# Combine stage: pairs of batches, eight gathered rows ahead, the product one batch behind in four banks

## Chip, core and metric

The kernel runs on one core of one Trainium2 chip. The metric is the device time of one execution in microseconds (us). A core has five engines that run side by side and meet through semaphores: TensorE (PE in the profile, its weight loads as PEld), VectorE (DVE), ScalarE (ACT), GpSimd (POOL) and SyncE (SP), which here only issues transfers.

## The reference, cut to what matters

The reference is a two-layer block over 128 batches of 128 rows of 256 features: attention, a mixture of eight experts, then a second attention that picks delays by correlation in the frequency domain, then a ternary feed-forward. The stage that the change touches ends the expert layer and begins the second attention:

```python
comb = jnp.where(kept[:, None], eout[flat], t)          # a row of the expert's output
out = (comb * factor[:, None]).reshape(B, S, D)
...
x = x + jnp.tanh(g_ffn[0]) * _L0_ffn_ref(_layernorm(x, axis=-1), ...)
...
q = (_layernorm(x) @ Wq + bq);  k = (ctx @ Wk + bk)
qf = jnp.fft.rfft(qt);  kf = jnp.fft.rfft(kt)
c = qf.real * kf.real + 1j * -(qf.imag * kf.imag)
corr = jnp.fft.irfft(c, n=Lq)
mean_value = jnp.mean(corr, axis=(1, 2))                # only this mean is used
```

Since only the mean over heads and channels is used, the kernel needs one number for each batch and frequency: the sum over features of (transformed row times a fixed 256 x 257 matrix) times (transformed context).

## The kernel before, in words

`build` runs the stages one after the other, each ended by a barrier of all engines. The change is in `combine_and_correlate` (L1312 to L1599 of the profile's line numbers), behind a preparation block that it does not touch (from L1334), and ahead of `pick_delays`, which reads the finished array `K.spec`. All 128 batches live in SBUF in `K.xres`, 256 columns each.

For each batch b the stage does this:

- **VectorE** `name_row` copies 128 row numbers into `at` (L1526). **GpSimd** `gather` (L1439) then fetches those rows of the experts' output from memory into `eo`, by an indirect transfer of 128 rows of 1 KB; four are ahead (`AHEAD`).
- **ScalarE** `weigh` scales the gathered rows into `u` (L1499). **VectorE** `update` adds them to `xres` (L1531), `stats` and `aggregate` (L1539, L1547) give mean and variance.
- **GpSimd** `deviation` makes 1/sqrt(variance + eps) in two instructions, `ve` (L1448) and `rs` (L1452).
- **VectorE** `normalise` writes the normalised rows `xh` (L1553).
- **TensorE** `spectra` transforms the context, `cb`, one matmul of 256 columns (L1469), and the rows, `xb`, two matmuls of 128 columns (L1476). **ScalarE** copies both out of PSUM, into `cf` (L1513) and `xfT` (L1517). `product` (L1485, L1486) multiplies `xfT` by the fixed matrix `gm` in two fp32 matmuls of 257 columns and closes with a bf16 matmul of three rows (`brow`).
- **VectorE** `reduce` multiplies the product by `cf` and sums it into `pc` (L1561), and `keep_sum` puts that sum into its column of `spec` (L1566).
- **SyncE** loads the context of batch b+2 into one of two buffers, once the transform of batch b is through (L1429).

An fp32 matmul is two passes on TensorE, and each pass has its own weight load: one matmul of the code is two MATMUL records of the trace.

The order of the work is written out by hand, one program for each engine: each is a loop over batches with waits on semaphores, and an engine does its program strictly in order. Batches 0 to 3 and the last 4 are unrolled, and the rest is a loop with four batches in its body (`quads`; `steps` for TensorE and SyncE). TensorE's program for batch b is: context transform of b, product of b-1, row transform of b. VectorE's is: name b+4, update b+1, reduce b-2, normalise b, stats b+1, keep sum of b-2, aggregate b+1. ScalarE's is: weigh b+2, `cf` of b, `xfT` of b. GpSimd's is: deviation of b+1, gather of b+4. There is one `xfT`, so ScalarE's copy of b waits for the product of b-1 (`act.wait_ge(gmm, b)`), and two each of `u`, `cf`, `xh` and the product's banks `gb`.

Of the kernel before, what the change touches and what calls it, by code (L numbers as in the profile page):

```python
# [15 lines left out]
P = 128  # L16
# [1295 lines left out]
def combine_and_correlate(nc, ctx, K):  # L1312
# [88 lines left out]
    AHEAD = 4  # L1401
# [3 lines left out]
    u = sb("u", [P, 2, D])  # L1405
# [7 lines left out]
    st, mv, ve, rs = sb("st", [P, 6]), sb("mv", [P, 2, 2]), sb("ve", [P, 1]), sb("rs", [P, 2])  # L1413
    xb, cb, gb = banks[0:2], banks[2:4], banks[4:6]
# [7 lines left out]
    with nc.Block() as block:  # L1422
# [10 lines left out]
        def _(pool):  # L1433
            def gather(b, r):
                pool.wait_ge(ats, b + 1)
# [7 lines left out]
            def deviation(b, p):  # L1443
                if not first(b, 1):
                    pool.wait_ge(rss, b)
                pool.wait_ge(mvs, b + 1)
                pool.sem_inc(K.passed, 1)
                pool.tensor_scalar(ve[:, :], mv[:, p, 1:2], LN_EPS, 1.0, ALU.add, ALU.mult).then_inc(ves, 1)  # L1448
                pool.wait_ge(ves, b + 1)
                if not first(b, 2):  # L1450
                    pool.wait_ge(xhs, b - 1)
                pool.tensor_tensor(rs[:, p:p + 1], ve[:, :], K.half[:, :], ALU.pow).then_inc(rss, 1)  # L1452

            for r in range(AHEAD):
                gather(r, r)
            deviation(0, 0)
            for b, r, h in quads(pool, n):
                if not last(b, n, 1):
                    deviation(b + 1, (r + 1) % 2)
                if not last(b, n, AHEAD):  # L1460
                    gather(b + AHEAD, r)

        @block.tensor
        def _(pe):
            def spectra(b, p, h):
# [4 lines left out]
                if not first(b, 1):  # L1470
                    product(b - 1, 1 - p)
# [8 lines left out]
            def product(b, p):  # L1480
                pe.wait_ge(xfs, b + 1)
                if not first(b, 2):
                    pe.wait_ge(prods, b - 1)
                for c in range(DC):
                    pe.matmul(gb[p][:, 0:DX], xfT[:, c * P:(c + 1) * P], gm[:, c, :], start=c == 0, stop=False)  # L1485
                pe.matmul(gb[p][:, 0:DX], dc[:, :], brow[:, :], start=False, stop=True).then_inc(gmm, 1)  # L1486

            for b, p, h in steps(pe, n):
                spectra(b, p, h)
            product(n - 1, 1)  # L1490

        @block.scalar
        def _(act):
            def weigh(b, r, h):

                act.wait_ge(got[r], 16 * h + 16)
                if not first(b, 2):
                    act.wait_ge(xs, b - 1)
                act.activation(u[:, r % 2, :], eo[:, r, :], ACT.Identity, bias=shift[:, bass.ds(b, 1)],  # L1499
# [4 lines left out]
            weigh(0, 0, 0)  # L1504
            weigh(1, 1, 0)
            for b, r, h in quads(act, n):
                p = r % 2
                if not last(b, n, 2):
                    weigh(b + 2, (r + 2) % AHEAD, h + (r + 2) // AHEAD)
                act.wait_ge(cfmm, b + 1)  # L1510
                if not first(b, 2):
                    act.wait_ge(prods, b - 1)
                act.activation(cf[:, p, 0:D], cb[p][:, 0:D], ACT.Copy).then_inc(cfs, 1)  # L1513
                act.wait_ge(xfmm, b + 1)
                if not first(b, 1):
                    act.wait_ge(gmm, b)
                act.activation(xfT[:, :], xb[p][:, 0:D], ACT.Copy).then_inc(xfs, 1)  # L1517

        @block.vector
        def _(dve):  # L1520
# [3 lines left out]
            def name_row(b, r):  # L1524
# [738 lines left out]
```

## Time and profile before

| | us |
|---|---|
| three runs, lowest, median, highest | 3506.92, 3514.03, 3515.98 |
| profiled execution, its own time | 3505.04 |
| span of its trace | 3503.1 |
| the stage's first gather to its last TensorE instruction | 2367.9 to 2693.6 |
| mean granted clock of TensorE over the span | 0.947 |

The trace is of one execution. Its span begins with the first instruction and ends with the last; the 1.9 us between span and time lie around it. Times in the trace count from the span's start. A row of the timeline gives start, duration, engine, line of the code, operation, what is written and what is read, and in brackets how long the engine was idle before and what ended that. A duration includes the way through the engine, so two instructions on one engine overlap in the rows, and what an engine can repeat is read from start to start.

### The profile page before, as it was taken

The numbers are of one execution on the slowest core, as the hardware profiler recorded it, in microseconds if no ns is written. First come the engines' busy times: TensorE is split into PE (matmuls) and PEld (weight loads), VectorE is DVE, ScalarE is ACT, GpSimd is POOL, SyncE is SP. The second block draws the span as 40 slices with busy tenths as digits, with TensorE's granted clock in tenths as the row PEclk, the third lists the DMA queues.
The fourth block names the chain that finished last, engine by engine and source line by source line (L and its number), as shares of the span: only waits on it lengthen the run. The fifth ranks groups of instructions, "written<-read, shape, count | busy, mean of one in ns | idle before, by whom it ended". The sixth has DMA issues, their size and how long they took to land. (4 is left out here: it accounts for less than half of the span.)

```text
span 3503.1 us, 92581 instructions
## 1 busy us (share of the span) xinstructions
PE 3002.4 (86%) x28905; PEld 2103.8 (60%) x29070; DVE 2298.8 (66%) x5092; ACT 1757.8 (50%) x3413; POOL 1077.3 (31%) x1990
## 2 busy tenths in 40 slices
PE   3999999999999811399999999988997997999998
PEld 2766767667777611166666666655664894555554
DVE  3888888889888788322222222226775337999997
ACT  1666666666666535322222222214553337888886
POOL 2222222222222147500111011007774902333333
PEclk8999999999999956699999999989998999999999
DMA  3455554455554323412222222113332552323332
GB/s 98 131 140 136 140 135 130 132 140 139 137 140 136 81 67 117 117 49 73 73 73 65 55 75 52 50 39 101 106 106 80 140 148 73 90 85 90 90 88 62
DMA packets 429002, 348.60 MB, mean 100 GB/s; under 512 B 197459, under 2 KB 404310, under 8 KB 428886
## 3 DMA queue, kind: packets, MB, share of 16 engines
q1 hardware_dynamic: 356342, 244.19, 26.9%
q10 hardware_dynamic: 56448, 54.54, 4.6%
q0 software_dynamic: 16096, 48.25, 4.4%
q8 instruction: 82, 1.34, 0.2%
q14 instruction: 34, 0.28, 0.0%
HBM read 164.73 MB, written 142.77 MB: 88 GB/s over the span
## 5 line engine op out<-in xcount | busy, mean ns | idle before, releaser
L1245 PE MATMUL d_hb<-d_tT,d_w 128*128 128x512 bf16 x1820 | 453.0, 384 | 145.1 <-DMA d_tT<-parts 109.0
L1303 DVE SCALAR_TENSOR_TENSOR d_hT<-d_hb,d_hT 128x512 bf16<-128x512 f32 x320 | 221.3, 691 | 540.6 <-ACT d_hT L1283 540.6
L1283 ACT ACTIVATE d_hT<-d_hb 128x512 bf16<-128x512 f32 x320 | 191.0, 597 | 546.9 <-PE d_hb L1245 546.9
L1257 PE MATMUL d_yb<-d_w,d_hT 128*128 128x256 bf16 x3840 | 458.4, 273 | 0.0
L1257 PEld LDWEIGHTS d_yb<-d_w,d_hT 128*128 128x128 bf16 x3840 | 375.8, 98 | 94.9 <-issue 0.5
L1245 PEld LDWEIGHTS d_hb<-d_tT,d_w 128*128 128x128 bf16 x1920 | 186.1, 99 | 331.3 <-issue 135.4
L758 DVE TENSOR_REDUCE a_negm<-a_s 128x8 f32<-128x1024 f32 x256 | 311.8, 1218 | 9.5 <-PE a_s L513 9.0
L669 ACT ACTIVATE a_pT<-a_st,a_maddT 128x1024 f32<-128x1024 f32 x256 | 285.2, 1114 | 18.6 <-PE a_st L527 17.6
L1867 PE MATMUL h_bank<-h_xT,h_wf 128*128 128x512 bf16 x960 | 249.9, 380 | 26.4 <-DMA h_xT<-parts 16.3
L1879 PE MATMUL h_bank<-h_wp,h_hT 128*128 128x256 bf16 x2048 | 265.1, 273 | 0.7 <-DVE h_hT L2088 0.7
L483 POOL TENSOR_SCALAR a_ve<-a_mv 128x1 f32<-128x1 f32 x128 | 24.3, 190 | 778.3 <-DVE a_mv L753 778.3
L1879 PEld LDWEIGHTS h_bank<-h_wp,h_hT 128*128 128x128 bf16 x2048 | 200.3, 98 | 78.1 <-DVE h_hT L2088 1.0
L2088 DVE SCALAR_TENSOR_TENSOR h_hT<-h_hf,h_lnw,h_hT 128x512 bf16<-128x512 f32 x256 | 205.1, 811 | 46.6 <-ACT h_hT L1952 46.5
L790 DVE RECIPROCAL a_coT<-a_pv 128x256 f32<-128x256 f32 x128 | 224.3, 1752 | 14.5 <-PE a_pv L572 11.6
L1439 POOL DMA_INDIRECT e_eo<-eout,e_at x128 | 129.6, 1012 | 266.8 <-DVE e_at L1526 230.2
L1225 POOL CAST d_w<-d_staging 128x2048 bf16<-128x2048 f32 x14 | 26.4, 1884 | 579.2 <-PE d_yb L1257 536.9
L1952 ACT ACTIVATE h_hT<-h_hf,h_lnw 128x512 bf16<-128x512 f32 x256 | 184.8, 722 | 14.9
L715 ACT ACTIVATE a_stg<-a_qk,a_bias 128x256 bf16<-128x256 f32 x256 | 107.2, 470 | 154.7 <-PE a_qk L597 154.7
L2003 POOL TENSOR_TENSOR h_osb<-h_osb,h_gu 128x256 f32<-128x256 f32 x128 | 116.9, 933 | 215.5 <-DVE h_osb L2122 215.5
L1867 PEld LDWEIGHTS h_bank<-h_xT,h_wf 128*128 128x128 bf16 x1024 | 95.3, 100 | 135.4 <-issue 46.8
L540 PE MATMUL a_o<-a_wvT,a_xT 128*128 128x256 bf16 x768 | 109.1, 280 | 73.3 <-DVE xres L745 73.2
L568 PE MATMUL a_pv<-a_pT,a_vz 128*32 128x128 f32 x4096 | 165.8, 281 | 0.0
(291 smaller groups left out, 6473.4 us busy)
## 6 DMA issues: line engine op xcount, KB each, us to landing
stacked<-a_stg SPq DMA_DIRECT2D x256, 128.0 KB
a_qst<-stacked SPq DMA_DIRECT2D x128, 192.0 KB
a_kst<-stacked SPq DMA_DIRECT2D x128, 192.0 KB
parts<-a_zeros SPq DMA_DIRECT2D x128, 160.0 KB
eout<-d_ys ACTq DMA_DIRECT2D x40, 512.0 KB
xres<-x SPq DMA_DIRECT2D x128, 128.0 KB
a_cin<-ctx SPq DMA_DIRECT2D x128, 128.0 KB
stacked<-a_stg ACTq DMA_DIRECT2D x128, 128.0 KB, 2.3
```

The source lines that it names most:

```text
L568: pe.matmul(pvbank[32 * i:32 * i + 32, u * P:(u + 1) * P], vz[:, buf, h, :], pT[:, u, tt, i, :], start=tt == 0, stop=tt == 1)
L669: act.activation(pT[:, u].rearrange("p t i k -> p (t i k)"), stbank[:, :], ACT.Exp, bias=maddT[:, bass.ds(b, 1)]).then_inc(exps, 1)
L758: dve.tensor_reduce(negm[:, :, u * half:(u + 1) * half], sbank[:, :].rearrange("p (t i k) -> p t i k", t=2, i=half), AX.X, ALU.max, negate ...
L790: dve.reciprocal(coT[:, :], pvbank[:, D:2 * D]).then_inc(rds, 1)
L1245: mm = pe.matmul(bank[:, 0:G], w1[:, ep, wp, c * FF + f * P:c * FF + (f + 1) * P], tT[:, p, tp, c, :], start=k == 0, stop=k == 5)
L1257: mm = pe.matmul(yb[s][:, 0:D], hT[:, f % RING, hp, s * P:(s + 1) * P], w2[:, ep, wp, f * D:(f + 1) * D], start=f == 0 and hp == 0 and wp ...
L1283: act.activation(hT[:, f % RING, 0, :], hb[f % 2][:, 0:G], ACT.Relu).then_inc(hh, 1)
L1303: dve.scalar_tensor_tensor(hT[:, f % RING, 1, :], hb[f % 2][:, 0:G], 0.0, hT[:, f % RING, 0, :], ALU.max, ALU.subtract).then_inc(hl, 1)
L1867: mm = pe.matmul(hb[f % 2][:, :], wf[:, c, f * P:(f + 1) * P], xT[:, p, part, c, :], start=k == 0, stop=k == 3)
L1879: mm = pe.matmul(y_of(p, s), hT[:, f % RH, part, s * P:(s + 1) * P], wp[:, f, :], start=f == 0 and part == 0 and s % 2 == 0, stop=f == FC ...
L1952: act.activation(hT[:, f % RH, 0, :], hf[:, f, :], ACT.Copy, scale=lnw[:, f:f + 1]).then_inc(hh, 1)
L2088: dve.scalar_tensor_tensor(hT[:, f % RH, 1, :], hf[:, f, :], lnw[:, f:f + 1], hT[:, f % RH, 0, :], ALU.mult, ALU.subtract).then_inc(hl, 1)
```

## The change

The four engines' programs of the stage's main block are rewritten; the work on each batch stays what it was.

- Eight gathered rows are ahead instead of four; `u` and `cf` have four buffers instead of two, `xfT` two instead of one, the product's banks `gb` four instead of two.
- TensorE's program for batch b is now: context transform of b, row transform of b, product of b-1. Within the product the bf16 matmul of three rows comes first, ahead of the wait for `xfT`.
- VectorE, GpSimd and the sums work on pairs of batches: row numbers of two batches in one copy, one `ve` and one `rs` instruction for two batches, two reductions side by side and one copy for both sums. The reductions of a pair stand two pairs back instead of two batches back, ahead of the normalisation of the pair.
- ScalarE weighs four batches ahead instead of two.
- VectorE, ScalarE and GpSimd loop over eight batches at a time (`octets`), TensorE over four (`quads`).

```diff
-    AHEAD = 4
+    AHEAD = 8
...
-    u = sb("u", [P, 2, D])
+    u = sb("u", [P, 4, D])
...
-    xfT = sb("xfT", [P, DC * P])
-    cf = sb("cf", [P, 2, DX])
-    prod = sb("prod", [P, DX])
-    pc = sb("pc", [P, 1])
+    xfT = sb("xfT", [P, 2, DC * P])
+    cf = sb("cf", [P, 4, DX])
+    prod = sb("prod", [P, 2, DX])
+    pc = sb("pc", [P, 2])
...
-    xb, cb, gb = banks[0:2], banks[2:4], banks[4:6]
+    xb, cb, gb = banks[0:2], banks[2:4], banks[4:8]
...
+            def deviations(b, pr):
                 if not first(b, 1):
+                    pool.wait_ge(rss, pr)
+                pool.wait_ge(mvs, b + 2)
                 pool.sem_inc(K.passed, 1)
+                pool.tensor_scalar(ve[:, :], mv[:, :, 1], LN_EPS, 1.0, ALU.add, ALU.mult).then_inc(ves, 1)
+                pool.wait_ge(ves, pr + 1)
+                if not first(b, 1):
+                    pool.wait_ge(xhs, b)
+                pool.tensor_tensor(rs[:, :], ve[:, :], half2, ALU.pow).then_inc(rss, 1)
 
             for r in range(AHEAD):
+                gather(r, r, r // 2)
+            deviations(0, 0)
+            for b, r, h in octets(pool, n):
+                if r % 2:
+                    continue
+                pr = 4 * h + r // 2
+                if not last(b, n, 2):
+                    deviations(b + 2, pr + 1)
                 if not last(b, n, AHEAD):
+                    gather(b + AHEAD, r, pr + AHEAD // 2)
+                    gather(b + AHEAD + 1, r + 1, pr + AHEAD // 2)
...
+            def product(b, p, k):
+                if not first(b, 4):
+                    pe.wait_ge(prods, b - 3)
+                pe.matmul(gb[k][:, 0:DX], dc[:, :], brow[:, :], start=True, stop=False)
                 pe.wait_ge(xfs, b + 1)
                 for c in range(DC):
+                    mm = pe.matmul(gb[k][:, 0:DX], xfT[:, p, c * P:(c + 1) * P], gm[:, c, :], start=False,
+                                   stop=c == DC - 1)
+                mm.then_inc(gmm, 1)
+
+            for b, r, h in quads(pe, n):
+                p = r % 2
+                context_spectrum(b, p, 2 * h + r // 2)
+                row_spectrum(b, p)
+                if not first(b, 1):
+                    product(b - 1, 1 - p, (r - 1) % 4)
+            product(n - 1, 1, 3)
...
+                if not last(b, n, 4):
+                    weigh(b + 4, (r + 4) % AHEAD, h + (r + 4) // AHEAD)
                 act.wait_ge(cfmm, b + 1)
+                if not first(b, 4):
+                    act.wait_ge(prods, b - 3)
+                act.activation(cf[:, r % 4, 0:D], cb[p][:, 0:D], ACT.Copy).then_inc(cfs, 1)
+                act.wait_ge(xfmm, b + 1)
                 if not first(b, 2):
+                    act.wait_ge(gmm, b - 1)
+                act.activation(xfT[:, p, :], xb[p][:, 0:D], ACT.Copy).then_inc(xfs, 1)
...
+            for b, r, h in octets(dve, n):
+                if r % 2:
+                    continue
+                pr = 4 * h + r // 2
+                k = (r + 2) % 4
                 if not last(b, n, AHEAD):
+                    name_rows(b + AHEAD, r)
+                if not last(b, n, 2):
+                    update(b + 2, k)
+                if not first(b, 4):
+                    reduce(b - 4, 0, r % 4, pr - 2)
+                    reduce(b - 3, 1, r % 4 + 1, pr - 2)
+                normalise(b, 0, pr)
+                if not last(b, n, 2):
+                    stats(b + 2, 0)
+                    update(b + 3, k + 1)
+                normalise(b + 1, 1, pr)
+                if not last(b, n, 2):
+                    stats(b + 3, 1)
+                    aggregate(b + 2, 0)
+                if not last(b, n, 2):
+                    aggregate(b + 3, 1)
+                if not first(b, 4):
+                    keep_sums(b - 4)
```

How the change moves the instructions is shown at two places. The first is TensorE's loop over batches, before, from one context transform to the next (`e_cin` is the context, `e_xh` the normalised rows, `e_xfT` their transform, `e_gm` the fixed matrix, `e_brow` the three rows in bf16):

```order
L1469 MATMUL e_bank<-e_cin,e_dft 128x256
L1485 MATMUL e_bank<-e_gm,e_xfT 128x257 x2
L1486 MATMUL e_bank<-e_brow,e_dc 128x257
L1472 REGISTER_ALU
L1476 MATMUL e_bank<-e_dft,e_xh 128x128 x2
L1469 MATMUL e_bank<-e_cin,e_dft 128x256
```

The same place of TensorE's loop with the change:

```order
L1475 MATMUL e_bank<-e_cin,e_dft 128x256
L1478 REGISTER_ALU
L1482 MATMUL e_bank<-e_dft,e_xh 128x128 x2
L1488 REGISTER_ALU
L1489 MATMUL e_bank<-e_brow,e_dc 128x257
L1492 MATMUL e_bank<-e_gm,e_xfT 128x257 x2
L1475 MATMUL e_bank<-e_cin,e_dft 128x256
```

The row transform of a batch stood between two products and now stands ahead of the product of the batch before; between the row transform of a batch and the product that reads it there was one context transform, and now there are also a whole product and the next row transform.

The second place is VectorE's loop. Before, one batch (`e_at` the row numbers, `e_prod` and `e_pc` the reduction and its sum):

```order
L1526 COPY e_at<-read 128x1
L1530 REGISTER_ALU
L1531 ISA
L1531 SCALAR_TENSOR_TENSOR xres<-xres,e_grow,e_u 128x256
L1561 ISA e_prod,e_pc<-e_bank,e_cf 128x257
L1561 ISA e_pc 128x1
L1553 TENSOR_SCALAR e_xh<-xres,e_mv,e_rs 128x256
L1539 BN_STATS e_st<-xres 128x6
L1566 ISA
L1566 COPY spec<-e_pc 128x1
L1547 BN_AGGR e_mv<-e_st 128x2
```

With the change, the part of a pair from its reductions on:

```order
L1573 ISA e_prod,e_pc<-e_bank,e_cf 128x257
L1573 ISA e_pc 128x1
L1573 ISA e_prod,e_pc<-e_bank,e_cf 128x257
L1573 ISA e_pc 128x1
L1561 REGISTER_ALU
L1564 TENSOR_SCALAR e_xh<-xres,e_mv,e_rs 128x256
L1551 BN_STATS e_st<-xres 128x6
L1543 ISA
L1543 SCALAR_TENSOR_TENSOR xres<-xres,e_grow,e_u 128x256
L1564 TENSOR_SCALAR e_xh<-xres,e_mv,e_rs 128x256
L1551 BN_STATS e_st<-xres 128x6
L1558 BN_AGGR e_mv<-e_st 128x2 x2
```

Both reductions of a pair now stand ahead of both normalisations, and the two aggregations stand together behind the second statistics.

## Rows read from the trace of the kernel before

**Rows 1.** Windows view: length, busy of PE, PEld, DVE, ACT, POOL; granted clock, DMA share, GB/s.

```profile
2400.00:2450.00 50.00, 49.17 (x224) 30.93 (x224) 38.71 (x165) 25.10 (x61) 38.22 (x62) 1.00 0.36 105
```

**Rows 2.** Waits, 2400 to 2680 us: who waited for whom, total us, times, longest.

```profile
ACT e_u L1499 <- DMA e_eo<-eout,e_at: 78.3, 111, 2.9
...
PEld e_bank L1485 <- ACT e_xfT L1517: 51.2, 114, 1.4
```

**Rows 3.** Timeline, one batch of the stage: TensorE, and ScalarE's copy of the row transform.

```profile
2499.84 0.71 PE L1476 MATMUL e_bank<-e_dft,e_xh 128*128 128x128 f32 x4
...
2500.39 0.60 PE L1469 MATMUL e_bank<-e_cin,e_dft 128*128 128x256 f32 x2
...
2500.59 0.38 ACT L1517 ACTIVATE e_xfT<-e_bank 128x256 f32<-128x256 f32 x1 [0.80 <-PE e_bank L1476]
...
2501.02 1.14 PE L1485 MATMUL e_bank<-e_gm,e_xfT 128*128 128x257 f32 x4
...
2502.09 0.28 PE L1486 MATMUL e_bank<-e_brow,e_dc 3*128 3x257 bf16 x1
...
2502.30 0.71 PE L1476 MATMUL e_bank<-e_dft,e_xh 128*128 128x128 f32 x4
```

**Rows 4.** Timeline, TensorE, one batch of the later stage `delayed_values`.

```profile
2852.62 0.61 PE L1778 MATMUL g_bank<-g_ci,g_cin 128*128 128x128 f32 x4
2853.07 1.03 PE L1768 MATMUL g_bank<-g_wvo,g_aT 128*128 128x256 f32 x4
2853.93 0.61 PE L1778 MATMUL g_bank<-g_ci,g_cin 128*128 128x128 f32 x4
```

**Rows 5.** Timeline, TensorE in `cross_attention`: three bf16 rows ahead of fp32 matmuls.

```profile
1006.64 0.28 PE L614 MATMUL a_o<-a_brow,a_ones 3*128 3x256 bf16 x1
1006.85 1.13 PE L616 MATMUL a_o<-a_woT,a_coT 128*128 128x256 f32 x4
```

**Rows 6.** Timeline, VectorE in the combine stage, one batch without waits.

```profile
2502.37 0.15 DVE L1526 COPY e_at<-read 128x1 uint32 x1 [0.34 <-issue]
...
2502.64 0.48 DVE L1531 SCALAR_TENSOR_TENSOR xres<-xres,e_grow,e_u 128x256 f32 x1
...
2503.04 0.42 DVE L1561 CUSTOM_DVE_ANT_0 e_prod<-e_bank,e_cf 128x257 f32<-128x257 f32 x1
...
2503.39 0.08 DVE L1561 DVE_READ_ACCUMULATOR2_ANT e_pc<- 128x1 f32 x1
2503.39 0.41 DVE L1553 TENSOR_SCALAR e_xh<-xres,e_mv,e_rs 128x256 f32 x1
...
2503.71 0.42 DVE L1539 BATCH_NORM_STATS2 e_st<-xres 128x6 f32 x1
2504.05 0.14 DVE L1566 COPY spec<-e_pc 128x1 f32 x1
2504.31 0.18 DVE L1547 BATCH_NORM_AGGREGATE e_mv<-e_st 128x2 f32<-128x6 f32 x1
...
2504.44 0.15 DVE L1526 COPY e_at<-read 128x1 uint32 x1
```

**Rows 7.** Timeline, GpSimd in the combine stage.

```profile
2503.39 0.99 POOL L1439 DMA_INDIRECT e_eo<-eout,e_at  x1 [0.28 <-issue]
...
2504.69 0.19 POOL L1448 TENSOR_SCALAR e_ve<-e_mv 128x1 f32<-128x1 f32 x1 [0.32 <-DVE e_mv L1547]
...
2504.97 0.56 POOL L1452 TENSOR_TENSOR e_rs<-e_ve,half 128x1 f32<-128x1 f32 x1
```

**Rows 8.** Tile view: instruction, durations ns minimum/median/maximum; `rs` of four values.

```profile
L1989 POOL TENSOR_TENSOR h_rs<-h_ve,half x32: 1006/1402/1403, 2896.8 to 3436.3; 128x4 f32<-128x4 f32 x32
```

**Rows 9.** Timeline, start of the combine stage.

```profile
2367.94 1.04 POOL L1439 DMA_INDIRECT e_eo<-eout,e_at  x1 [230.19 <-DVE e_at L1526]
...
2374.28 0.42 DVE L1553 TENSOR_SCALAR e_xh<-xres,e_mv,e_rs 128x256 f32<-128x256 f32 x1 [0.74 <-POOL e_rs L1452]
```

**Rows 10.** Transfers: output and input, issues, KB each, median us to landing.

```profile
g_cin<-ctx SPq DMA_DIRECT2D x128, 128.0 KB, 2.3
```

More of the change, by code:

```diff
@@ L1433, in _, with gather @@
         def _(pool):
-            def gather(b, r):
-                pool.wait_ge(ats, b + 1)
+            half2 = K.half[:, 0:1].broadcast_to([P, 2])
+            def gather(b, r, pr):
+                pool.wait_ge(ats, pr + 1)
                 if not first(b, AHEAD):
@@ L1469, in spectra, with row_spectrum @@
                 pe.matmul(cb[p][:, 0:D], dft[:, :], cin[:, p, :], start=True, stop=True).then_inc(cfmm, 1)
-                if not first(b, 1):
-                    product(b - 1, 1 - p)
+            def row_spectrum(b, p):
                 pe.wait_ge(xhs, b + 1)
@@ L1503, in _ @@
             act.wait_ge(preset, 2)
-            weigh(0, 0, 0)
-            weigh(1, 1, 0)
-            for b, r, h in quads(act, n):
+            for r in range(4):
+                weigh(r, r, 0)
+            for b, r, h in octets(act, n):
                 p = r % 2
-                if not last(b, n, 2):
-                    weigh(b + 2, (r + 2) % AHEAD, h + (r + 2) // AHEAD)
+                if not last(b, n, 4):
+                    weigh(b + 4, (r + 4) % AHEAD, h + (r + 4) // AHEAD)
                 act.wait_ge(cfmm, b + 1)
+                if not first(b, 4):
+                    act.wait_ge(prods, b - 3)
+                act.activation(cf[:, r % 4, 0:D], cb[p][:, 0:D], ACT.Copy).then_inc(cfs, 1)
+                act.wait_ge(xfmm, b + 1)
                 if not first(b, 2):
[L1512 to L1517, printed above, removed]
+                    act.wait_ge(gmm, b - 1)
+                act.activation(xfT[:, p, :], xb[p][:, 0:D], ACT.Copy).then_inc(xfs, 1)
         @block.vector
@@ L1574, in _ @@
                                      ).then_inc(factors, 1)
[L1575 to L1576 removed]
+            for r in range(0, AHEAD, 2):
+                name_rows(r, r)
             dve.wait_ge(factors, 2)
[L1578 to L1599 removed]
+            for p in range(2):
+                update(p, p)
+                stats(p, p)
+            for p in range(2):
+                aggregate(p, p)
+            for b, r, h in octets(dve, n):
[3 more added lines that the diff above has]
+                k = (r + 2) % 4
+                if not last(b, n, AHEAD):
+                    name_rows(b + AHEAD, r)
[14 more added lines that the diff above has]
+                    aggregate(b + 3, 1)
+                if not first(b, 4):
+                    keep_sums(b - 4)
+            for b in (n - 4, n - 2):
+                reduce(b, 0, b % 4, b // 2)
+                reduce(b + 1, 1, b % 4 + 1, b // 2)
+                keep_sums(b)
+            dve.wait_ge(ps, n // 2)
 def pick_delays(nc, ctx, K):
```

94 lines of the change are left out of this document (24 added, 70 removed).

## The prediction, made before the changed kernel was run

> **What bounds the kernel now.** I read the busy shares by window first, then the waits of the stage, then the timeline of single batches. The change touches one stage, so the question is what sets its pace. In the window from 2400 to 2450 us TensorE is busy 49.17 of 50 us at a granted clock of 1.00 (2.4 GHz), VectorE 38.71, GpSimd 38.22, ScalarE 25.10 [rows 1]. But a busy TensorE need not be a full one. The list of waits has 114 of the product for ScalarE's copy `xfT`, 51.2 us in 280 us [rows 2]. That is the idle time of the weight loads, which run ahead of the passes; what the passes lose is read from the timeline [rows 3]: row transform at 2499.84, context transform at 2500.39, ScalarE's copy of the row transform 2500.59 to 2500.97, product at 2501.02, bf16 matmul at 2502.09, next row transform at 2502.30. The period is 2.46 us a batch, and 128 of them are 315 us, all of the stage but its start. The largest wait of all, 78.3 us of ScalarE for gathered rows [rows 2], is not on that ring: `xfT` starts when the row transform is through.
>
> What in the 2.46 us is no work? Four passes of 256 columns take 0.86 us, from 2853.07 to 2853.93, and four of 128 take 0.45 us where the weights were loaded ahead [rows 4]. So:
> - The context transform (two passes of 256) should last 0.43 us; the product starts 0.63 us after it. **0.20 us is the wait for ScalarE's copy.**
> - The product (four passes, about 0.86) lasts 1.07 us to the bf16 matmul. The row transform lasts 0.55 us, not 0.45, behind the bf16 matmul. I read the 0.10 as a weight load that nothing covers, and the product, which starts after a wait, pays it too; then 0.11 us is left for the change from fp32 to bf16.
> - The bf16 matmul lasts 0.21 us [rows 3].
>
> Together 0.55 + 0.63 + 1.07 + 0.21 = 2.46.
>
> **TensorE's new ring.** Between the row transform of a batch and its product there now stand a bf16 matmul, a whole product, a context transform and another row transform. The copy (0.38 us plus 0.04 and 0.05 on either side [rows 3]) is covered by more than 2 us of these. The same instructions are left, and one change to bf16 and back for each batch: context transform 0.43, row transform 0.45, change 0.11, bf16 matmul 0.21, uncovered load 0.10, product 0.86. Sum **2.16 us**. The bf16 matmul ahead of fp32 ones is in the trace in another stage: 1006.64 to 1006.85, again 0.21 us [rows 5]. The saving is 0.30 us a batch, **38.4 us** for 128.
> The lower end of the saving: the change to bf16 now comes behind passes of 128 columns, which no row shows next to a 257-column matmul; if it cost as much again, 0.11 more, the saving is 0.19 us, 24.3 us in all. The upper end: if it were covered altogether, 0.41 us, 52.5 us. I take the row's value for the same change of type.
> The uncovered load is 0.10 of the 0.30. [Rows 4] show four 128-column loads and four 256-column passes in 1.31 us, the sum of the passes, so loads do run under fp32 matmuls. The Trainium skill, "TensorE: Matmul & The Clock Gate", section "The mechanism", says that a weight load overlaps matmuls in flight only when its row group differs; every load here uses all rows. By that rule each load would be bare wherever it stands, only the 0.20 would go, and the gain would be 25.6 us ahead of the start's cost. The trace disagrees with it.
>
> **VectorE, which now has to keep up,** may take 4.32 us for a pair. From start to start [rows 6]: row numbers to update 0.27, update to reduction 0.40, reduction to normalise 0.35, normalise to stats 0.32, stats to next 0.34, a 128x1 copy to aggregate 0.26, aggregate to row numbers 0.13. A pair is 0.27 + 0.40 + 0.43 (reduction to its read, and 0.08 for the read) + 0.35 + 0.32 + 0.34 + 0.40 + 0.32 + 0.34 + 0.26 + 0.26 + 0.13 = 3.82, and a turn of the loop, whose 0.34 us of idle stands in the first of [rows 6], comes once in four pairs: **3.9 us**. One copy of row numbers and one of sums are gone for each pair. Cover: 0.4 us a pair. The durations of the same rows sum to 4.3 us for a pair (4.4 with the loop); they overlap by 0.08 each: normalise starts at 2503.39 for 0.41 us, stats at 2503.71.
> The Trainium skill, "VectorE: DVE Perf Modes", section "The DRAIN you can't avoid", says that the next instruction waits until the pipe is empty. By that rule the pair takes 4.4 us, VectorE sets the pace at 2.20 us, and the result is a rival below. The starts in the rows speak against it.
> A new wait: both reductions stand ahead of both normalisations, and the second reads the product of b-3, which TensorE ends 1.28 us (0.11 + 0.21 + 0.10 + 0.86) after the row transform of b-2. Then 0.4 later normalise b starts, is ready 0.4 after that, at about 2.1, and is needed at 3.85 (two periods less 0.45). The second of the pair is ready at 3.2 for 6.0. What is queued behind that wait (statistics of the next pair, then GpSimd, then its normalisation) has 1.0 us to spare: aggregates end at 3.9, `ve` and `rs` at 4.9 to 5.0, normalise of the next pair is due at 6.0.
>
> **GpSimd** for a pair: `ve` 0.28, `rs` of two values, idle 0.28, two gathers. One value takes 0.56 [rows 7], four take 1.01 to 1.40 [rows 8]; an estimate for two, a third of the way, is 0.71 to 0.84. A gather takes 0.99 and 0.28 of idle ahead of it [rows 7], 1.27. Sum 0.28 + 0.71 + 2 x 1.27 + 0.1 = 3.6, or 3.8 us, under 4.32. ScalarE has 25.10/50 x 2.46 = 1.24 us of work in a batch [rows 1]. Its waits for gathered rows go, as a gather now has over 8 us, and they were worth nothing.
>
> **The start.** GpSimd issues all gathers ahead of the first deviation, and there are eight now: the last starts at 2367.94 + 7 x 1.27 = 2376.8 and ends at 2377.9; then 0.1 of idle, `ve` 0.28, `rs` 0.71 to 0.84 and 0.05, so the first normalise comes at 2379.1 instead of 2374.28 [rows 9]. That is **+4.8 us** in which TensorE has nothing to do, between 4.5 and 5.5. At the end nothing changes: one product, one reduction, one copy.
>
> **Sum.** -38.4 + 4.8 = **-33.6 us**. The profiled execution, 3505.0 us (span 3503.1), would be 3471.4. It is 9.0 below the median of the runs shown, 3514.0; taken from that, the forecast is **3480.4 us**. What a measurement of this kernel can tell from no change is about 0.3%, 10.5 us.
>
> **Rivals.**
> - *VectorE or GpSimd sets the pace.* The cover is 0.4 us a pair by rows of one batch, and the reduction waits for more semaphores now. For it: both were busy 0.77 of a slower period. Against: the counts and the starts. With 4.4 us a pair, 2.20 a batch: 0.26 x 128 - 4.8 = 28.5 saved, 3485.5; with 4.6, 2.30: 0.16 x 128 - 4.8 = 15.7, 3498.3.
> - *Only the wait goes, not the load* (or the change of type costs 0.1 more at its new place): 0.20 x 128 - 4.8 = 20.8 saved, 3493.2. For it: the bf16 matmul has 0.10 us around it whose cause no row names. Against: [rows 4].
> - *The context's load ends on the other side.* SyncE loads context b+2 when the transform of b is through; there are two buffers as before. At 2.46 us the load had 2 x 2.46 - 0.43 = 4.49 us and nobody waited; at 2.16 it has 3.89. A load of that size lands in 2.3 us in a later stage [rows 10], but there without gathers beside it, and these now come in twos. The rows bound it by 2.3 and 4.49. It decides from 3.89 on; at 4.49 TensorE's period is 2.46 again, and the start makes it 4.8 slower, 3518.8; if two gathers push it to 4.8, the period is 2.62, 0.16 x 128 + 4.8 = 25 slower, 3539. Against: 2.3 is far below 3.89.
> - *The change does not do what it says*: the copy of `xfT` comes late because ScalarE, which does its program in order, waits in `weigh` for a gather. It would take a gather later than 8 us; before it had about two periods and was late by 0.7 us a batch (78.3 us over 111 [rows 2]). Then the wait stays, 3519.
>
> **Chances.** Forecast 0.72 (its own range 3468 to 3492); VectorE or GpSimd 0.12; the load or the change of type 0.08; context load 0.05, of which 0.03 slower by more than 0.3%; change without effect 0.03, of which 0.01 slower. Faster by over 0.3%: 0.92, counting all of the first three. Within 0.3%: 0.04. Slower: 0.04. The range takes in the dearer switch and most of VectorE's case above, and a cheaper switch and a median like the profiled execution below: 3468 to 3500.
>
> **What would show it.** Row transforms 2.16 us apart (2.14 to 2.18); no wait of the product for `xfT`; the bf16 matmul 0.56 after the row transform or so; VectorE idle about 0.4 us a pair, mostly ahead of the second reduction, released by TensorE; first normalise near 2379.1; no wait for gathered rows once the stage runs. I am wrong if the period is above 2.25: then the engine that TensorE's row transform or VectorE's reduction waits for says which rival holds, and if the context transform waits for a transfer it is the third.

## The result and the profile after

The changed kernel takes **3473.5 us** (median of 4 runs, 3472.6 to 3474.7) against 3512.7 for the kernel before on the same chip (4 runs, 3506.9 to 3516.0): ratio 0.989, 95% interval 0.9873 to 0.9908, or 39.2 us less by the medians. Measured once more, in five rounds, it was 3471.6 against 3504.9: ratio 0.9895 (0.9877 to 0.9913), 33.3 us. The forecast was 3480.4 with 33.6 us saved.

The profiled execution is 3472.6 us, its span 3471.0 at a mean clock of 0.946. The windows view, columns as in [rows 1]:

```profile
2400.00:2450.00 50.00, 50.00 (x257) 40.64 (x256) 41.09 (x164) 29.43 (x70) 35.20 (x48) 1.00 0.43 124
```

TensorE runs 257 counted instructions instead of 224 in the same 50 us, at the same clock; VectorE and ScalarE are busier because more batches pass, GpSimd less because one `ve` and one `rs` serve two batches. The timeline of TensorE over one batch, with ScalarE's copy of the row transform, against [rows 3]:

```profile
2501.32 0.59 PE L1475 MATMUL e_bank<-e_cin,e_dft 128*128 128x256 f32 x2
...
2501.54 0.63 PEld L1482 LDWEIGHTS e_bank<-e_dft,e_xh 128*128 128x128 f32 x4
2501.76 0.61 PE L1482 MATMUL e_bank<-e_dft,e_xh 128*128 128x128 f32 x4
...
2502.29 0.09 PEld L1489 LDWEIGHTS e_bank<-e_brow,e_dc 3*128 3x128 bf16 x1
2502.30 0.28 PE L1489 MATMUL e_bank<-e_brow,e_dc 3*128 3x257 bf16 x1
...
2502.40 0.38 ACT L1529 ACTIVATE e_xfT<-e_bank 128x256 f32<-128x256 f32 x1
...
2502.50 0.73 PEld L1492 LDWEIGHTS e_bank<-e_gm,e_xfT 128*128 128x128 f32 x4
2502.50 1.14 PE L1492 MATMUL e_bank<-e_gm,e_xfT 128*128 128x257 f32 x4
...
2503.48 0.59 PE L1475 MATMUL e_bank<-e_cin,e_dft 128*128 128x256 f32 x2
```

From start to start: context transform 0.44, row transform 0.54, bf16 matmul 0.20, product 0.98. The sum of these rounded steps is 2.16; of the stage's 127 intervals between row transforms 125 are 2.15. The weight loads (PEld) of the row transform start 0.22 us ahead of its first matmul, under the matmuls before; those of the bf16 matmul and of the product start with it. The copy ends at 2502.78 and is first read by the product after 2504, so nothing waits for it. The waits from 2400 to 2640 us, the first five:

```profile
ACT e_cf L1525 <- PE e_bank L1475: 77.0, 98, 0.8
POOL e_ve L1450 <- DVE e_mv L1558: 34.8, 53, 1.0
DVE e_prod L1573 <- PE e_bank L1492: 24.0, 53, 0.7
POOL e_eo L1441 <- issue: 22.9, 87, 0.3
...
ACT e_cf L1525 <- DVE e_pc L1573: 11.7, 14, 0.8
```

Both large waits of [rows 2] are gone. All engines but TensorE now wait for their turn, and no row of the list has TensorE or its weight loads as the one who waits. Nothing waits for the context either: its load landed 2.3 us after its issue in the median and 3.7 at most, and the prediction had 3.89 for it. The start, against [rows 9]:

```profile
2370.46 1.04 POOL L1441 DMA_INDIRECT e_eo<-eout,e_at  x1 [227.08 <-DVE e_at L1538]
...
2379.53 0.96 POOL L1441 DMA_INDIRECT e_eo<-eout,e_at  x1 [0.30 <-issue]
...
2381.61 0.41 DVE L1564 TENSOR_SCALAR e_xh<-xres,e_mv,e_rs 128x256 f32<-128x256 f32 x1 [4.01 <-POOL e_rs L1454]
```

From the first gather to the first normalise it is 11.15 us, before 6.34. TensorE starts the stage at a granted clock of 0.50 (1.2 GHz) in both kernels, after 4.81 us of idle before and 9.91 after, and the clock is 1.00 from 2378.8 us before and from 2387.3 after. The first product in either trace, before and then after, has rows of nearly twice the 1.14 us of later ones:

```profile
2376.61 1.92 PE L1485 MATMUL e_bank<-e_gm,e_xfT 128*128 128x257 f32 x4
```

```profile
2385.26 2.08 PE L1492 MATMUL e_bank<-e_gm,e_xfT 128*128 128x257 f32 x4
```

(The stage itself begins 2.5 us later; earlier stages, which are the same code, took so much longer in this execution.)

The stage's account, in the two profiled executions: from the first gather to the end of TensorE's last matmul it took 325.7 us and takes 289.5, **36.2 less**. From the first row transform to the last, 127 intervals, it was 316.3 and is 274.7, 41.6 less:

- 125 intervals at the usual 2.46 and 2.15 (0.309 between them): 38.6.
- The first two intervals, at the low clock: 4.04 + 2.46 before, 1.87 + 3.68 after, as the first product now stands in the second of them: 1.0.
- Three long intervals that the kernel before has later, 2.84, 3.14 and 3.40: 2.0. In the first, ScalarE's `weigh` had waited 1.70 us for gathered rows and its copy `xfT`, next in its program, came late. The other two come behind 2.83 us in which GpSimd stood still ahead of a gather:

```profile
2396.39 0.60 ACT L1499 ACTIVATE e_u<-e_eo,e_shift,wexp 128x256 f32<-128x256 f32 x1 [1.70 <-DMA e_eo<-eout,e_at]
...
2648.34 0.99 POOL L1439 DMA_INDIRECT e_eo<-eout,e_at  x1 [2.83 <-issue]
```

GpSimd stands still for 2.01 us in the changed kernel too (at 2612.3), but with eight rows ahead no interval there is longer. The start costs 4.8 and the end 0.6.

### The profile page after: what moved, and what is told of

It reads as the page before. It is cut to its first block and busy times, and to the rows that moved or that the text cites. A ratio compares the mean times of both kernels' runs of the same rounds, so it can differ in the third digit from the quotient of the medians.

```text
span 3471.0 us, 91917 instructions
## 1 busy us (share of the span) xinstructions
PE 2969.3 (86%) x28905; PEld 2134.4 (61%) x29070; DVE 2286.4 (66%) x4964; ACT 1762.1 (51%) x3413; POOL 1033.9 (30%) x1862
```

## The experiments

Two theories were to be told apart. **Mine:** the gain is TensorE's ring, made shorter by the order on it; the pairs and the further reduction give VectorE and GpSimd room. **The rival:** the order alone does it, or the eight gathers do, and the rest is ballast. "Period" below is the mean distance of row transforms over the stage, 2.49 before (2.46 is the usual one) and 2.16 after (2.15 the usual one). No run keeps the pairs and the eight gathers and goes back to TensorE's old order; that TensorE's wait for `xfT` would stay then is read from [rows 3], where nothing but TensorE and ScalarE stands in it.

**1. The order alone**, on the kernel before: the product behind the row transform, `xfT` twice.

```diff
-                if not first(b, 1):
-                    product(b - 1, 1 - p)
                 pe.wait_ge(xhs, b + 1)
...
                 mm.then_inc(xfmm, 1)
+                if not first(b, 1):
+                    product(b - 1, 1 - p)
```

> The kernel before, with TensorE's new order alone (context transform of b, row transform of b, product of b-1) and two buffers of xfT; reductions, single batches, four gathers and two product banks stay. Theory (the order needs the reductions to stand further back): VectorE reduces b-2 ahead of normalise b, and the product of b-2 now ends just before the context transform of b. From that end to the row transform of b stand 0.06 + 0.35 (reduction to normalise) + 0.41 + 0.05 = 0.87 us instead of the 0.43 of the context transform, and the first load is bare (0.10): period 0.87 + 0.10 + 0.45 + 0.11 + 0.21 + 0.10 + 0.86 = 2.70 us, so about 31 us slower than before, with the row transform waiting for xh. Rival (the order is all that the change needs): period 2.15, 38 us faster.

3535.8 us against 3502.9, ratio 1.0088 (1.0070 to 1.0105): slower, period 2.73 (2.65 the usual one). The timeline of one batch shows the ring through the reduction:

```profile
2501.88 0.28 PE L1486 MATMUL e_bank<-e_brow,e_dc 3*128 3x257 bf16 x1
...
2502.19 0.43 DVE L1561 CUSTOM_DVE_ANT_0 e_prod<-e_bank,e_cf 128x257 f32<-128x257 f32 x1 [0.51 <-PE e_bank L1486]
...
2502.54 0.41 DVE L1553 TENSOR_SCALAR e_xh<-xres,e_mv,e_rs 128x256 f32 x1
...
2503.01 0.71 PE L1474 MATMUL e_bank<-e_dft,e_xh 128*128 128x128 f32 x4 [0.22 <-DVE e_xh L1553]
```

VectorE does its program in order. Its reduction waits for the product that just ended, the normalisation is queued behind it, and TensorE waits for that: a new wait in the place of the old one. So the reductions must go further back.

**2. Order, and reductions three batches back** (`gb` and `cf` four times), still one batch at a time and four gathers.

```diff
-                if not first(b, 2):
-                    reduce(b - 2, p)
+                if not first(b, 3):
+                    reduce(b - 3, (r + 1) % 4)
```

> The same, with the reductions three batches back, four product banks and four cf buffers, but no pairs and four gathers. Theory (TensorE is free now, and GpSimd's single steps are next): GpSimd needs per batch gather to ve 1.10, ve to rs 0.28, rs to gather 0.85 = 2.23 us at least, more where ve is slow; VectorE 2.09. Period 2.23 to 2.35, 14 to 29 us faster than before, no cost at the start, GpSimd or VectorE without idle. Rival (pairing is worth nothing): period 2.15 and 39 us faster.

3504.1 against 3502.9, ratio 0.9999 (0.9989 to 1.0009), period 2.47: **nothing gained, and I had expected 2.23 to 2.35.** The waits from 2420 to 2600:

```profile
ACT e_u L1499 <- DMA e_eo<-eout,e_at: 96.5, 73, 1.7
PEld e_bank L1474 <- DVE e_xh L1553: 32.5, 73, 0.7
...
DVE xres L1531 <- ACT e_u L1499: 21.7, 52, 0.7
POOL e_ve L1448 <- DVE e_mv L1547: 18.8, 54, 0.6
```

They form a ring. The timeline follows one of them:

```profile
2499.61 0.99 POOL L1439 DMA_INDIRECT e_eo<-eout,e_at  x1 [0.18 <-POOL e_rs L1452]
...
2502.64 0.60 ACT L1499 ACTIVATE e_u<-e_eo,e_shift,wexp 128x256 f32<-128x256 f32 x1 [1.15 <-DMA e_eo<-eout,e_at]
...
2503.57 0.48 DVE L1531 SCALAR_TENSOR_TENSOR xres<-xres,e_grow,e_u 128x256 f32 x1
...
2505.24 0.18 DVE L1547 BATCH_NORM_AGGREGATE e_mv<-e_st 128x2 f32<-128x6 f32 x1
...
2505.62 0.19 POOL L1448 TENSOR_SCALAR e_ve<-e_mv 128x1 f32<-128x1 f32 x1 [0.36 <-DVE e_mv L1547]
...
2506.74 1.00 POOL L1439 DMA_INDIRECT e_eo<-eout,e_at  x1 [0.29 <-POOL e_rs L1452]
```

A gather (2499.61), its weighed rows, their update, aggregate and `ve`, and behind `rs` the next gather of this ring: 7.13 us for three batches, or 2.38 a batch; other turns are longer, up to 7.9. GpSimd issues its gather behind a deviation that needs the update, and with four rows ahead the update needs a gather three batches old.

**3. The same with eight gathers** (`AHEAD = 8`, loops by `octets`).

```diff
-    AHEAD = 4
+    AHEAD = 8
...
-            for b, r, h in quads(pool, n):
+            for b, r, h in octets(pool, n):
```

> e_single with eight gathers ahead instead of four (single batches, the first deviation behind all eight gathers). e_single ran at 2.46 us a batch and not at 2.23 to 2.35, although neither VectorE nor GpSimd was without idle. Theory (a ring of three batches through the gather: gather of b+4 at 2499.61, weighed at 2502.64, its update at 2503.57, aggregate 2505.24, ve 2505.62, next gather but two 2506.74, 7.13 to 7.4 us for three batches; it was just covered before, and takes the place of the wait for xfT): with eight ahead the ring spans seven batches and is gone, the period falls to GpSimd's 2.23 to 2.3, less 4.8 us at the start (here one batch needs fewer aggregates, so 4 to 5): 16 to 25 us faster than the kernel before. Rival (GpSimd alone held e_single at 2.46): no change, 4 us slower than the kernel before.

3503.0 against 3507.8, ratio 0.9984 (0.9975 to 0.9993): 5 us, where 16 to 25 were expected. The waits for gathered rows are gone, yet the period is 2.43. Two groups of the timeline, one batch after another, show what is left:

```profile
2503.71 0.48 DVE L1531 SCALAR_TENSOR_TENSOR xres<-xres,e_grow,e_u 128x256 f32 x1
2503.76 0.48 POOL L1448 TENSOR_SCALAR e_ve<-e_mv 128x1 f32<-128x1 f32 x1
2504.33 0.56 POOL L1452 TENSOR_TENSOR e_rs<-e_ve,half 128x1 f32<-128x1 f32 x1
2504.93 0.41 DVE L1553 TENSOR_SCALAR e_xh<-xres,e_mv,e_rs 128x256 f32 x1 [0.39 <-POOL e_rs L1452]
...
2506.23 0.51 DVE L1531 SCALAR_TENSOR_TENSOR xres<-xres,e_grow,e_u 128x256 f32 x1
2506.28 0.19 POOL L1448 TENSOR_SCALAR e_ve<-e_mv 128x1 f32<-128x1 f32 x1
```

GpSimd's `ve` lasts 0.19 or, in 47 of 74 cases from 2420 to 2600, 0.40 to 0.48 in most; in run 2 it was over 0.25 only 5 times of 128, so this bound is not the one of run 2. The period is 2.26 about the short ones and 2.50 to 2.52 about the long. GpSimd now sets the pace: it waits for VectorE's statistics in 9 batches only, and VectorE waits for its `rs` in 47.

Both `ve` shown start 0.05 us behind an update. In the trace's nanoseconds, those that start up to 46 ns behind it take 0.19, and the update takes up to 0.507 instead of 0.485; the 73 of the stage that take over 0.25 all start 51 ns or more behind it and end 0.05 us after its end. So one is held off by the other, and which one it is hangs on which comes first.

**4. Is it the update that makes `ve` long?** The same kernel with `u` in PSUM (the banks come from `xb` and `cb`, one each instead of two).

```diff
-    u = sb("u", [P, 2, D])
...
-    xb, cb, gb = banks[0:2], banks[2:4], banks[4:8]
+    xb, cb, u, gb = banks[0], banks[1], banks[2:4], banks[4:8]
```

> e_single8 with the weighed rows u in PSUM instead of SBUF, so that VectorE's update has one input from SBUF and not two (to make room, the context and row transforms have one bank each instead of two). In e_single8 the period is 2.26 us where GpSimd's ve takes 0.19, and 2.50 where it takes 0.41 to 0.48, which is when it starts 0.05 us behind an update and ends with it (update 2503.71 to 2504.19, ve 2503.76 to 2504.24); 47 of 74 ve are such. Theory (an update with two SBUF inputs keeps GpSimd from reading SBUF until it ends; pairs help because ve then stands behind the aggregates): all ve take 0.19, the period is 2.26 throughout instead of 2.43 on average, and the kernel is 18 to 24 us faster than e_single8, some 26 faster than the kernel before. Rival (ve is slow for another reason, such as its own wait or any VectorE instruction beside it): ve as long as before, and the same time as e_single8 within 4 us.

3482.2 against 3507.7, ratio 0.9923 (0.9911 to 0.9935), period 2.27. The tile view of `ve` in this kernel (least, median, most ns), then its timeline:

```profile
L1447 POOL TENSOR_SCALAR e_ve<-e_mv x128: 185/190/192, 2378.8 to 2666.7; 128x1 f32<-128x1 f32 x128
```

```profile
2502.33 0.48 DVE L1530 SCALAR_TENSOR_TENSOR xres<-xres,e_grow,e_bank 128x256 f32 x1
2502.46 0.19 POOL L1447 TENSOR_SCALAR e_ve<-e_mv 128x1 f32<-128x1 f32 x1
```

`ve` still runs beside the update, 78 times of 128 from 50 ns or more behind its start, and is never long. So the blocking needs the update's second input in SBUF. The Trainium skill, "SBUF — State Buffer", section "Who interferes with whom", says that a VectorE instruction with two SBUF inputs contends with a GpSimd instruction that reads SBUF, and that the one that issues first blocks the other; the traces agree (up to 0.48 with both in SBUF, 0.19 with one in PSUM). `rs`, which also reads SBUF, took up to 0.73 in run 3 and 0.575 at most here. The changed kernel gets there in another way: its one `ve` for two batches comes behind two aggregates, and is 0.19 in the median (187 to 468 ns over 64).

**5. Eight gathers alone**, on the kernel before.

```diff
-    AHEAD = 4
+    AHEAD = 8
...
-            for b, r, h in quads(pool, n):
+            for b, r, h in octets(pool, n):
```

> The kernel before with eight gathers ahead and nothing else. Theory (TensorE waits for ScalarE's copy in every batch, and the waits for gathers stand beside that): period stays 2.46, ScalarE's 78 us of waits for gathers are gone, some 4 to 5 us slower for the start. Rival (the gather ring had a share in the 2.46): period below 2.44.

One run, 3505.5 against a median of 3507.8, where 4 to 5 us more were expected; one run can't tell these apart. In the trace the stage took 328.2 us, 2.5 more than before: the first normalise comes 10.9 us after the first gather, 4.5 later, and the 127 intervals (2.46 the usual one) add up to 314.4 instead of 316.3. There is no wait for gathered rows from 2400 to 2680. So the 78.3 us of waiting in [rows 2] were worth 2 us at most, next to nothing, as the prediction said. That holds for the kernel before only: run 2 shows the same wait as the bound, once the `xfT` wait is gone.

**6. The changed kernel with four gathers.**

```diff
-    AHEAD = 8
+    AHEAD = 4
...
-                    gather(b + AHEAD, r, pr + AHEAD // 2)
-                    gather(b + AHEAD + 1, r + 1, pr + AHEAD // 2)
+                    gather(b + AHEAD, r % AHEAD, pr + AHEAD // 2)
+                    gather(b + AHEAD + 1, r % AHEAD + 1, pr + AHEAD // 2)
```

> The changed kernel with four gathered rows ahead instead of eight; pairs, banks and order stay. Theory (with pairs the gather of b+4 stands behind the deviation of b+2 and ahead of the update of b+4, a ring of one pair): landing 3.2, weigh 0.65, from the update to the second aggregate 3.34, GpSimd's two instructions 1.1, idle 0.28 = 8.6 us a pair, period 4.3 us, some 270 us slower than the changed kernel. Rival (eight are only a cushion, as the waits for gathers in the kernel before were worth nothing): period below 2.3.

One run, 3719.8 us, 248 above the changed kernel; period 4.20. The timeline:

```profile
2502.53 0.98 POOL L1441 DMA_INDIRECT e_eo<-eout,e_at  x1 [0.30 <-issue]
...
2504.20 0.60 ACT L1511 ACTIVATE e_u<-e_eo,e_shift,wexp 128x256 f32<-128x256 f32 x1 [6.11 <-DMA e_eo<-eout,e_at]
...
2504.99 0.48 DVE L1543 SCALAR_TENSOR_TENSOR xres<-xres,e_grow,e_u 128x256 f32 x1 [4.41 <-ACT e_u L1511]
...
2508.51 0.19 POOL L1450 TENSOR_SCALAR e_ve<-e_mv 128x2 f32<-128x2 f32 x1 [5.00 <-DVE e_mv L1558]
```

Each pair goes through the whole chain gather, row, update, statistics, `ve`, gather: 8.3 to 8.8 us for two batches. TensorE has gaps, and its granted clock was 0.85 here from 2420 to 2600 us against 1.00. Pairs without eight rows ahead are the slowest kernel of all.

**7. The bf16 matmul last again**, as before, in the changed kernel.

```diff
-                pe.matmul(gb[k][:, 0:DX], dc[:, :], brow[:, :], start=True, stop=False)
...
+                pe.matmul(gb[k][:, 0:DX], dc[:, :], brow[:, :], start=False, stop=True).then_inc(gmm, 1)
```

> The changed kernel with the bf16 matmul of three rows at the end of the product again, behind the fp32 ones. Theory (each change of type costs the same wherever it stands): bf16 matmul 1.07 after the product's start, next context transform 0.21 to its first load, which is now the bare one; period 2.15 as in the changed kernel. Rival (moving it ahead of the wait gained something, or its place behind 128-column passes matters): period 2.05 or 2.25.

One run, 3465.5 us, period 2.17 (2.16 the usual one), against 2.16 (2.15) in the changed kernel:

```profile
2501.23 1.03 PE L1491 MATMUL e_bank<-e_gm,e_xfT 128*128 128x257 f32 x4
...
2502.19 0.28 PE L1493 MATMUL e_bank<-e_brow,e_dc 3*128 3x257 bf16 x1
...
2502.40 0.70 PE L1475 MATMUL e_bank<-e_cin,e_dft 128*128 128x256 f32 x2
```

Where the small matmul stands made no difference here, as the product did not wait for its input; one change of type each way is paid at either place.

**8. Without the bf16 matmul**, to shorten TensorE's ring and see who is next. The kernel leaves out the three rows' part of the sums.

```diff
-                pe.matmul(gb[k][:, 0:DX], dc[:, :], brow[:, :], start=True, stop=False)
```

> The changed kernel with the bf16 matmul of three rows left out (the bias part of the product is missing from the sums). It takes 0.42 us from TensorE's period, which leaves 0.43 + 0.45 + 0.86 = 1.74. Theory (VectorE needs 3.9 us for a pair and is next): period 1.95 to 2.0, VectorE with next to no idle, about 22 us faster than the changed kernel. Rivals: GpSimd at 3.6 to 3.8 a pair is the slower one only where rs takes 0.9, then GpSimd has no idle and VectorE some; if another ring binds first (context load, 2 x 1.74 - 0.43 = 3.05 us) the context transform waits for a transfer.

One run, 3441.5 us, period 1.93. The windows view:

```profile
2420.00:2600.00 180.00, 171.59 (x924) 142.47 (x923) 163.83 (x649) 118.63 (x277) 143.79 (x185) 1.00 0.44 135
```

TensorE is no longer at 180 of 180, and its weight loads wait for `xh`. A pair takes 2 x 1.93 = 3.86 us on VectorE. Not all of this is VectorE's own: it was idle for 16.2 of the 180 us, of them 5.9 in 23 waits for `rs`, so GpSimd has a share in this pace. A pair without a wait and without a turn of the loop, from the update at 2502.47 to the one at 2506.11, takes 3.64 us. I had expected a period of 1.95 to 2.0 and 22 us less than the changed kernel; the stage took 259.2 us, 30.3 less. Two things are settled: the cover that I gave VectorE (4.32 less 3.9) was there, and a pair does not take the 4.4 us of the rule on draining. The bf16 matmul with its changes costs 2.153 - 1.746 = 0.41 us a batch (1.746 is the shortest period, TensorE without a wait), against my 0.11 + 0.21 + 0.10.

**9 and 10. The changed kernel again, and its start mended:** the first deviations are issued behind the fifth gather instead of the eighth.

```diff
-            for r in range(AHEAD):
+            for r in range(5):
                 gather(r, r, r // 2)
             deviations(0, 0)
+            for r in range(5, AHEAD):
+                gather(r, r, r // 2)
```

> The changed kernel once more, beside the kernel before on the same chip, as the base for the kernels of this call. Theory: the stage itself gives 36 us (the difference of the two traces from the stage's first gather to TensorE's last end); what the medians showed beyond that is the spread between executions of the attention stage. So 34 to 40 us faster, about 3473. If the other stages gain too, two traces will show it there.

> The changed kernel with GpSimd's first deviation behind the fifth gather instead of the eighth. Theory (the eight gathers ahead of the first deviation cost 4.8 us at the start): the aggregates of batches 0 and 1 are there 6.65 us after the first gather starts, so the first normalise comes 7.8 us after it instead of 11.15, the third normalise at about 12.7, still in time, and the whole is 3.3 us faster than the changed kernel; period 2.15 as before. Rival (GpSimd, late with the gathers of 5 to 7, holds up the second pair and gives it back): gain 0 to 1 us.

3471.6, ratio 0.9895 (0.9877 to 0.9913), 33.3 us less by the medians where 34 to 40 were expected, and 3464.6, ratio 0.9874 (0.9856 to 0.9892). First gather to first normalise is 7.5 us instead of 11.15, so 3.65 us are shown in the trace; the medians differ by 7.0, and what is above 3.65 is no more than the two intervals leave open.

**11 and 12. TensorE in pairs too:** four transforms, two bf16 matmuls, then eight fp32 passes, so that there is one change of type for two batches; `xfT` four and `cf` eight times, reductions at the end of VectorE's pair, the start as in run 10. Run 12 has four `xh` buffers besides.

```diff
-                if not first(b, 1):
-                    product(b - 1, 1 - p, (r - 1) % 4)
+                if p and not first(b, 2):
+                    k = (r - 3) % 4
+                    product_start(b - 3, k)
+                    product_start(b - 2, k + 1)
+                    product(b - 3, k)
+                    product(b - 2, k + 1)
```

> A version meant to beat both: first deviation behind the fifth gather; TensorE in pairs too (context and row transforms of two batches, then both bf16 matmuls, then the fp32 products of the two batches before), reductions at the end of VectorE's pair, four buffers of xfT, eight of cf. TensorE for a pair: 4 transforms 1.76, one change 0.11, two bf16 matmuls 0.21 + 0.11, one bare load 0.10, products 1.72 = 4.0 us, a period of 2.0; VectorE needs 3.9. Theory (one change of type less in two batches is worth 0.15 us a batch): period 2.0 to 2.05, 13 to 19 us faster than the changed kernel, and 3 more from the start. Rival (VectorE and GpSimd are too close and the rings lock): period 2.15 or more.

> e_pair_pe with four buffers of xh instead of two. e_pair_pe ran at 2.07 us where TensorE's own work is 2.0: the row transform waits for xh in 32 of 86 batches, behind the turn of VectorE's loop. Theory (VectorE is at 3.9 to 4.0 us a pair and only the unevenness reaches TensorE): period 2.00 to 2.04, 4 to 9 us faster than e_pair_pe. Rival (VectorE's mean pace is the bound): 2.07 as before, no change.

3457.9, ratio 0.9857 (0.9836 to 0.9877), period 2.07 where 2.00 to 2.05 was expected, and 13.7 us under the changed kernel where 16 to 22 were: from 2420 to 2600 the row transform waited 32 times, 10.1 us in all, for `xh`, whose two buffers it frees late. With four buffers: 3453.5 against 3507.8, ratio **0.9846** (0.9833 to 0.9860), period 2.04, waits 14 times, 3.8 us. Against run 11, 4 to 9 us less were expected, and by the ratios it is 3.9. The intervals of the two ratios overlap, so what the four buffers are worth is shown in the waits and the period, not in the whole time. Either is some 50 us under the kernel before. TensorE's timeline in run 12:

```profile
2502.36 0.61 PE L1484 MATMUL e_bank<-e_dft,e_xh 128*128 128x128 f32 x4
2502.89 0.39 PE L1491 MATMUL e_bank<-e_brow,e_dc 3*128 3x257 bf16 x2
2503.21 2.00 PE L1496 MATMUL e_bank<-e_gm,e_xfT 128*128 128x257 f32 x8
2505.06 0.59 PE L1477 MATMUL e_bank<-e_cin,e_dft 128*128 128x256 f32 x2
```

From the first bf16 matmul to the fp32 ones it is 0.32 us, with one of them 0.20. So the second costs 0.12 us, and the rest of the 0.20 is paid once for both.

**What the runs say together.** The rival falls: the order alone costs 31 us (by its ratio), eight gathers alone change nothing. The parts one after another, in microseconds against the kernel before: order +31; with reductions further back 0; with eight gathers -5; with pairs (the changed kernel) -33 to -39. In place of the pairs, `u` in PSUM gives -25 (run 4). Each part takes away the wait that the one before it uncovered, and the gain comes with the last.

## Why the prediction was right, and where it was not

- **The ring of TensorE.** Predicted 2.16 a batch, measured 2.15, and 2.16 in the mean. The terms: product 0.98 (0.86 + 0.10 predicted), context transform 0.44 (0.43), bf16 0.20 (0.21), row transform 0.54 (0.45 + 0.11). The change of type behind 128 columns costs what it cost behind 256.
- **The weight load.** I charged one bare load, 0.10, and held that the rest are hidden, against the sentence of the Trainium skill on row groups ("TensorE: Matmul & The Clock Gate", section "The mechanism"). Had every load been bare wherever it stands, only the 0.20 could have gone, 2.26 us; 2.15 was measured. The same section also says that a load into the background weight buffer is pulled ahead of matmuls in flight. No row names that buffer, but the trace agrees in that loads do run ahead: those of the row transform start 0.22 us before it. The split of the 0.41 around the bf16 matmul into 0.11, 0.21 and 0.10 is mine. The rows show that neither its own load nor the first one behind it starts ahead; a bf16 pass alone took about 0.12 (run 12).
- **The start.** Predicted +4.8, measured +4.81. Two small errors cancel in it: the last of the eight gathers starts 9.07 us after the first, not 8.89, and from there to the first normalise it is 2.08, not 2.3. That TensorE begins at half the clock is no term of the prediction; it does so in both kernels.
- **VectorE.** Predicted 3.9 us for a pair, measured 3.86 in run 8; that this is so near is in part luck, as 0.13 of it are waits for `rs`, and a pair without a wait or a turn of the loop took 3.64 where I had 3.82. The Trainium skill, "VectorE: DVE Perf Modes", section "The DRAIN you can't avoid", also says that an instruction which is not held starts earlier, and the trace agrees with that: the rows overlap by 0.08. Idle ahead of the second reduction, released by TensorE: 24.0 us over 53 pairs, 0.45 a pair, with 0.4 predicted.
- **GpSimd.** `rs` of two values was put at 0.71 to 0.84; the median is 0.84 (688 to 924 ns), and 0.72 in run 8. The difference goes with the update beside it: the 54 `rs` of the changed kernel that overlap an update have a median of 0.845, the 10 others 0.714, and in run 8 it is 0.781 for 28 and 0.716 for 36. So the cheap end of the estimate is the instruction by itself, and neither end had an effect.
- **The sum.** -33.6 predicted, -36.2 in the stage. The 38.4 for the period came out as 38.6. Missing were 1.0 us of the first two intervals and 2.0 of the three long ones, which a kernel that is always at its usual pace does not have; 0.6 at the end goes the other way. The span of the profiled execution became 32.1 us shorter: of the stage's gain 2.5 went in earlier stages and 1.6 in later ones, whose code is the same. The differences of the medians (39.2, 33.3) hold such spread too: the kernel before had medians from 3502.9 to 3512.7 in different sets of runs.
- **A wait that I called off the ring.** The prediction has ScalarE's wait for gathered rows "not on that ring". It misses that ScalarE copies `xfT` behind `weigh`. In one batch of the kernel before this cost 0.38 us.
- **A step that was right for the kernel before and would have misled for the change:** "they were worth nothing", of the waits for gathered rows. Run 5 bears it out but for 2 us, run 2 shows that the wait is the next bound at 2.4 us a batch, so that without the eight rows the change gives nothing (one batch at a time) or loses 200 us (pairs, run 6). I had costed the part with a sentence, "a gather now has over 8 us", and not worked out what holds if it has four.
- **What I did not see:** `ve` held off by the update. I took 0.28 from `ve` to `rs`, from a row in which it ran by itself, though 40 of the 128 in the trace of the kernel before were long (0.30 to 0.48). In the changed kernel 6 of 64 are; with one batch at a time and eight gathers it costs 0.2 us a batch.
- **Left open:** why whole runs of one kernel differ by a few microseconds from set to set. The traces show where: the first gather of this stage starts anywhere from 2363.3 to 2374.8 us in the 14 traces, though all that stands ahead of it is the same code.

## What to carry to other kernels

When a wait goes, follow every other ring (TensorE through the reduction, GpSimd through the gather) with its number of buffers and divide its length by the batches in it: the largest quotient is the new pace, and a wait that was worth nothing may lie on it. A move may help only together with others: here the order alone was slower, the eight gathers alone were worth nothing, both with the reductions further back gave 5 us, and the rest came with the pairs or with `u` in PSUM. And count the changes of type on TensorE: a three-row bf16 matmul between fp32 ones cost 0.41 us, and a second one beside it 0.12.

## What the hardware showed that I had not expected

- A GpSimd instruction of 0.19 us on 128 values became 0.40 to 0.48 beside a VectorE instruction with two SBUF inputs, when it started 51 ns or more behind it, and ended 0.05 us after it; up to 46 ns behind, it took 0.19 and VectorE's became up to 0.02 longer. With one of the inputs in PSUM it was 0.19 always (runs 3 and 4).
- GpSimd's power of two values took 0.714 us in the median without an update beside it and 0.845 with one (changed kernel); with one value 0.56.
- A weight load started with the matmul ahead of its own, except at a change of type: the loads of the bf16 matmul and of the first fp32 one behind it started only with their own matmuls (2502.29 and 2502.50 in the changed kernel), and the next load 0.107 us after that fp32 matmul (2502.61).
- TensorE's granted clock from 2420 to 2600 us was 0.85 with gaps and a period of 4.20 (run 6), and 1.00 in every kernel with a period of 2.73 or less.
